# Both weight transposes of a head pair between the gate and up chunks, in two PSUM banks

**Profile.** One profiled execution on the slowest core, in us unless ns is written; L12 is line 12 of the kernel. 1 busy time (PEld: TensorE's weight loads), 2 busy tenths in 40 slices (PEclk: granted clock), 3 DMA queues, 4 the chain that ended last, 5 costly groups with the idle time before them and its releaser, 6 DMA issues.

```text
span 2313.4 us, 59543 instructions
## 1 busy us (share of the span) xinstructions
PE 2194.0 (95%) x18560; PEld 2075.0 (90%) x18560; DVE 1705.3 (74%) x5326; ACT 1322.1 (57%) x5147; POOL 797.3 (34%) x1189
## 2 busy tenths in 40 slices
PE   3699999999999999999999999999999999999997
PEld 3599999999999899999999999989999999999997
DVE  4477777777777777777777777777777777777765
ACT  2565555665555665555665555665555665555662
POOL 1433323333323333323333323333323333323322
PEclk9599999999999999999999999999999999999999
DMA  4211110011110011110011110011110011110000
GB/s 113 74 31 36 35 31 21 16 34 34 34 32 21 16 34 34 34 30 22 17 34 34 34 31 22 17 34 34 34 30 21 18 34 34 34 30 21 16 21 10
DMA packets 60803, 72.25 MB, mean 31 GB/s; under 512 B 14820, under 2 KB 46820, under 8 KB 60760
## 3 DMA queue, kind: packets, MB, share of 16 engines
q1 hardware_dynamic: 51544, 63.02, 10.2%
q0 software_dynamic: 9216, 8.69, 1.6%
HBM read 28.78 MB, written 8.55 MB: 16 GB/s over the span
## 4 chain that ended last, share of the span: by engine, by line
PE 55%; issue 13%; POOL 11%; DVE 10%; ACT 8%; DMA 2%; POOLq 0%; DVEq 0%; SPq 0%; ACTq 0%
PE ps L491 14%; PE ps L402 13%; PE ps L504 8%; PE ps L405 7%; ACT p L612 6%; PE ps L473 4%; POOL h L1085 4%; DVE nmx L828 3%; POOL h_lo L1143 3%; PE ps L450 2%; DVE xn L805 2%; PE ps L365 2%; PE ps L425 1%; PE ps L433 1%; ACT pT L619 1%
## 5 line engine op out<-in xcount | busy, mean ns | idle before, releaser
L1143 POOL TENSOR_TENSOR h_lo<-th,h_hi 128x348 fp32r<-128x348 f32 x384 | 366.0, 971 | 511.6 <-ACT h_hi L631 510.8
L612 ACT ACTIVATE p<-ps,nmx 87x87 f32<-87x87 f32 x1536 | 489.4, 337 | 43.4 <-DVE nmx L828 40.9
L473 PE MATMUL ps<-yT,w_hi 128*128 128x348 f32 x1536 | 494.3, 323 | 0.0
L473 PE MATMUL ps<-yT,w_rest 128*128 128x348 f32 x1536 | 369.2, 322 | 0.0
L491 PE MATMUL ps<-w_down,h_hi 128*116 128x384 f32 x1152 | 331.0, 343 | 0.0
L612 ACT ACTIVATION_READ_ACCUMULATOR p<-ps,nmx 87x1 f32 x1536 | 322.5, 210 | 0.0
L473 PE MATMUL ps<-yT,w_lo 128*128 128x348 f32 x768 | 278.8, 363 | 31.9 <-DVE th L850 29.8
L1085 POOL DMA_INDIRECT h<-in_x_dram,idx x96 | 126.4, 1317 | 478.7 <-issue 430.2
L473 PEld LDWEIGHTS ps<-yT,w_hi 128*128 128x128 f32 x1536 | 291.3, 190 | 0.0
L473 PEld LDWEIGHTS ps<-yT,w_rest 128*128 128x128 f32 x1536 | 268.9, 189 | 0.0
L491 PE MATMUL ps<-w_down,h_lo 128*116 128x256 f32 x1152 | 260.8, 281 | 0.0
(11 more groups left out here) (118 smaller groups left out, 4556.6 us busy)
## 6 DMA issues: line engine op xcount, KB each, us to landing
v<-vt SPq DMA_DIRECT2D x64, 240.0 KB
xt<-in_x_dram SPq DMA_DIRECT2D x32, 336.0 KB
v<-vt SPq DMA_DIRECT2D x64, 144.0 KB
out_dram<-acc SPq DMA_DIRECT2D x32, 252.0 KB
v<-vt SPq DMA_DIRECT2D x64, 48.0 KB
v<-vt SPq DMA_DIRECT2D x64, 39.0 KB
v<-vt SPq DMA_DIRECT2D x64, 30.0 KB
h<-in_x_dram,idx POOLq DMA_INDIRECT x96, 4.1
```

Source lines behind the costliest of these rows:

```text
L473: last = mm(dst, w[:, c0:c0 + 128], yT[:, xk, :], start=(k == 0), stop=(k == 4))
L612: af(p[:, u % 2, b, :], ps[0:KEEP, u % 2, b * KEEP:(b + 1) * KEEP], ACT.Exp, scale=-1.0, bias=nmx[:, u // 2 % 2, u % 2, b:b + 1], accum_ou ...
L1143: q.tensor_tensor(h_lo[:, c, :], th[:, c % 4, :], h_hi[:, c, :].bitcast(F32), ALU.subtract).then_inc(S["h_los"], 1)
```

**Timings so far.**

| | before |
|---|---|
| median of 3 runs | 2313.56 us (2313.51 to 2313.69) |
| the profiled execution, its time and its span | 2315.16 us, 2313.4 us |
| TensorE busy (matmuls) | 2194.0 us, 95% |
| VectorE busy | 1705.3 us, 74% |
| ScalarE busy | 1322.1 us, 57% |
| GpSimd busy | 797.3 us, 34% |
| granted TensorE clock, mean | 0.987 |

**Task.**

```python
x: (128, 125, 192) float32
def tok(x):                                   # token selection
    xn = layernorm(x) * gamma + beta
    _, idx = top_k(einsum('bnd,d->bn', xn, w) + b, 87)
    return take_along_axis(x, idx[..., None], axis=1)
def attn(x):                                  # 12 heads of 64
    q, k, v = split(x @ w_qkv)                # 192 -> 3 x 768
    p = softmax(q @ k.T * 64 ** -0.5)         # 87 x 87 per clip and head
    return (p @ v) @ w_out + b_out
def expert(x, gw, uw, dw):                    # 192 -> 384 -> 192
    return (silu(x @ gw) * (x @ uw)) @ dw
def ffn(x):
    w = top 2 of sigmoid(x @ router_w + routing_bias), divided by their sum
    return expert(x, shared) + sum(w[e] * expert(x, routed[e]) for e in 0..2)
h = tok(x)
h = h + attn(layernorm(h))
h = h + ffn(layernorm(h))
```

**Modification.** The two blocks of transposes of a pair stand together, after the round's even expert chunk; before, the first stood ahead of that chunk and the second behind it. The even unit's block goes to bank 3 and the odd one's to bank 2, so the wait for `out_features` of the pair before, and that for `f_idx`, move from `weigh_v` to the even block. The wait for the copy of the block before (`pte`) reaches two units back. `p` has four slots, so the exponentials wait for the transposes of four units back. On ScalarE both copies of transposed weights stand behind the even exponentials and the even tanh. The order of VectorE's instructions is the same.

```diff
-        p_v = sb("p", [128, 2 * HU * KEEP])
-        p = p_v[0:KEEP, :].rearrange("q (r a n) -> q r a n", r=2, a=HU)
+        p_v = sb("p", [128, 4 * HU * KEEP])
+        p = p_v[0:KEEP, :].rearrange("q (r a n) -> q r a n", r=4, a=HU)
...
-            def transpose_p(g, u):
+            def transpose_p(g, u, ranked):
                 wait(pe, S["pnm"], g, UNITS, u + 1)
-                if u > 0:
-                    wait(pe, S["pte"], g, UNITS, u)
+                if u == 0 and ranked:
+                    wait(pe, S["f_idx"], g + 1, 1, 1)
+                if u % 2 == 0 and u > 0:
+
+                    k = u // 2
+                    wait(pe, S["oev_a" if k % 2 else "oev_d"], g, OC // 2, (k + 1) // 2)
+                if u % 2 == 1 and u > 1:
+                    wait(pe, S["pte"], g, UNITS, u - 1)
                 for b in range(GB):
-                    last = mm(ps[0:KEEP, 2, b * KEEP:(b + 1) * KEEP], p[:, u % 2, b, :], ident[0:KEEP, 0:KEEP],
+                    last = mm(ps[0:KEEP, 3 - u % 2, b * KEEP:(b + 1) * KEEP], p[:, u % 4, b, :], ident[0:KEEP, 0:KEEP],
                               start=True, stop=True, is_transpose=True)
                 last.then_inc(S["t_pe"], 1)
...
-            def weigh_v(g, k, ranked=False):
+            def weigh_v(g, k):
 
                 wait(pe, S["pte"], g, UNITS, 2 * k + 2)
                 if k == 0:
                     wait(pe, S["ld_v"], g, 16 * V_MOVES, 16 * V_MOVES)
-                if k == 0 and ranked:
-                    wait(pe, S["f_idx"], g + 1, 1, 1)
-                if k > 0:
-
-                    wait(pe, S["oev_a" if k % 2 else "oev_d"], g, OC // 2, (k + 1) // 2)
...
-                    if attn and k >= 1:
-                        transpose_p(g, 2 * k - 2)
                     if ffn:
                         gate_up(g + -1, 2 * k, attn) if k < PH else down(g + -1, 0)
                         if k == PH:
                             down(g + -1, 1)
                     if attn and k >= 1:
-                        transpose_p(g, 2 * k - 1)
+                        transpose_p(g, 2 * k - 2, nxt)
+                        transpose_p(g, 2 * k - 1, nxt)
...
             def exponentials(g, u):
...
-                if u >= 2:
-                    wait(act, S["t_pe"], g, UNITS, u - 1)
+                if u >= 4:
+                    wait(act, S["t_pe"], g, UNITS, u - 3)
...
-                af(pT[:, u % 2, :, :], bank(2, KEEP, HU * KEEP).rearrange("q (a n) -> q a n", a=HU),
+                af(pT[:, u % 2, :, :], bank(3 - u % 2, KEEP, HU * KEEP).rearrange("q (a n) -> q a n", a=HU),
...
-                    if attn and k >= 1:
-                        copy_pT(g, 2 * k - 2)
                     if attn and k < PH:
                         exponentials(g, 2 * k)
                     if ffn and k < PH:
                         tanh_gate(g + -1, 2 * k)
                     if attn and k >= 1:
+                        copy_pT(g, 2 * k - 2)
                         copy_pT(g, 2 * k - 1)
                     if attn and k < PH:
                         exponentials(g, 2 * k + 1)
```

More of the change, by code:

```diff
@@ L531, in step @@
                     if attn and k >= 1:
-                        weigh_v(g, k - 1, nxt)
+                        weigh_v(g, k - 1)
                 if nxt:
@@ L608, in exponentials @@
                 wait(act, S["snmx"], g, PH, u // 2 + 1)
-                if u >= 2:
-                    wait(act, S["t_pe"], g, UNITS, u - 1)
+                if u >= 4:
+                    wait(act, S["t_pe"], g, UNITS, u - 3)
                 for b in range(GB):
-                    af(p[:, u % 2, b, :], ps[0:KEEP, u % 2, b * KEEP:(b + 1) * KEEP], ACT.Exp, scale=-1.0,
+                    af(p[:, u % 4, b, :], ps[0:KEEP, u % 2, b * KEEP:(b + 1) * KEEP], ACT.Exp, scale=-1.0,
                        bias=nmx[:, u // 2 % 2, u % 2, b:b + 1], accum_out=psum[:, u % 4, b:b + 1]).then_inc(S["sexp"], 1)
@@ L835, in normalise_weights @@
                 wait(dve, S["srec"], g, UNITS, u + 1)
-                v.tensor_tensor(p[:, u % 2, :, :], p[:, u % 2, :, :],
+                v.tensor_tensor(p[:, u % 4, :, :], p[:, u % 4, :, :],
                                 rsum[:, u % 4, :].unsqueeze(2).to_broadcast([KEEP, HU, KEEP]),
```

**Effect.** The kernel now needs 4.2% more time.

| | before | after |
|---|---|---|
| median | 2313.62 us (2313.51 to 2315.51) | 2409.65 us (2409.56 to 2413.85) |
| ratio to before, 95% interval | | 1.042 (1.0404 to 1.0435) |
| span of the profiled execution | 2313.4 us | 2412.1 us |
| mean granted TensorE clock | 0.987 | 0.974 |

A forecast was written before the change was run, and what follows sets the result against it. It took TensorE, busy 95% of the span, as the bound. Added waits and copies summed to 2.5 us in each of 31 steps, 77 us, taken as 73 us because other waits may hide some: 2387 us, range 2350 to 2408 us.

The forecast's parts named there:

- The two waits: TensorE in rounds 3 and 5, waiting for VectorE's copy of bank 3: next chunk starts 1.1 us later in each.
- The copies ahead of the odd exponentials: On ScalarE, both 0.46 us copies of transposed weights delay the odd exponentials: 0.1 to 0.2 us a round, 0.3 a step.
- the prediction's three terms: Each step: 1.1 us for round 3's wait, 1.1 for round 5's, 0.3 for ScalarE's copies; 2.5 us in all.
- The step that failed: TensorE over the whole kernel: mean granted clock given as 0.987, with no time added for a lower clock.
- The way to the other side: VectorE's copy does not end the wait; 15.0 us and part of 26.3 us of waits return: about 2290 us; faster 0.04.

**Why the prediction was right in direction and short in size.**

**The main cause.** The even block of transposes now writes bank 3, so TensorE waits in round 3 and in round 5 of every step until VectorE has copied the heads' output of the pair before out of it. That copy stands in VectorE's queue behind a row maximum and two gating operations, and in round 5 behind 2.19 us of normalising the next group as well. The product with v, late in the round, had never waited for it from 200 to 2100 us of the kernel before. In the changed kernel TensorE waits 125.1 us for it. With the two copies made by ScalarE a round earlier, and all else of the change kept, the kernel took 2310.7 us instead of 2409.65 (2313.6 before). With nothing of the change but this wait put into the kernel before, it took 2390.0 us. The waits make a step 2.21 us longer, 68.5 us in all, and the falls of TensorE's clock that go with them, nearly all at the wait of round 5, add the other 30 us. Part of what the move of the two copies gives back has nothing to do with the wait: in the kernel before it saved 18.7 us (2295.0 us).

**The two waits: right.** The prediction worked out from VectorE's rows (with 2 x 0.37 = 0.74 us for the two blocks, which it wrote as 0.75) that the odd expert chunk would start 1.1 us later in each of the two rounds. It started 1.10 us later in round 3 and 1.34 us later in round 5. The 0.2 us more in round 5 is VectorE's: its row maximum started 2.74 us after the scores (1112.51 - 1109.77) where it had been 2.54 us (1065.80 - 1063.26), since the scores came earlier by what round 4 had gained, while the exponentials that VectorE waited for did not.

**The copies ahead of the odd exponentials, for which the prediction added 0.3 us a step: not to be seen in the changed kernel.** Rounds 1 and 2 kept their 5.6 us, and round 4 even took 0.18 us less. A cost of this size is there when the waits are not: with the late copies on ScalarE in both kernels, the new order took 15.7 us more than the old one (2310.7 against 2295.0 us), about 0.5 us a step. There the next scores of rounds 3 and 4 begin 0.05 us after the odd exponentials, against 0.24 us in the old order, so what the prediction named is on the path; how much of the 15.7 us is its share, and how much the place of the blocks makes, is open. Together the prediction's three terms made 2.5 us a step, and at the full clock a step grew by 2.21 us (69.32 to 71.53): 68.5 us in 31 steps, against 77 us by its sum and the 73 us it took.

**The step that failed: that TensorE's clock stays as it was.** The prediction named the mean clock of 0.987 and then priced the added waits as idle time only. But the profiled span grew by 98.7 us, and the 30.2 us beyond the 68.5 lie in 13 longer steps. They go with the clock: the steps 1 to 30 have 15 stretches in which the granted clock falls from 1.00 to 0.50, 2.4 to 1.2 GHz, 71.7 us together, where the kernel before has none. In each of the 13 steps there is one in or up to 1.0 us behind the wait of round 5. A stretch of 3.4 us makes the step about 1.5 us longer and one of 6.8 us about 2.8 us longer; in one of these eight transposes took 1.45 us instead of 0.82. The other two stretches stand in round 2 of two steps, behind a wait for VectorE's gating. That round took 8.1 us in the kernel before and 9.2 and 9.4 us here. With only the wait of round 3 left, it took 9.1 us in the step where the clock fell and 8.1 us in the one where it did not, so this growth is the clock's too. The prediction put this term at nothing. Its 73 us and these 30 us would have made 2417 us: its other terms, 4.5 us too high, hid a little of what was missing, which is luck.

The Trainium skill, in "TensorE: Matmul & The Clock Gate", Part 1, says that a hardware block sets TensorE's clock by how busy the engine has recently been, and that it knows only a full and a half rate. The trace of the changed kernel agrees: the granted clock of its stretches is 1.00 or 0.50, and each fall in steps 1 to 30 comes inside a wait of TensorE or up to 1.0 us after its end.

**Which wait brings the clock down.** With the 1.5 us wait of round 3 alone the kernel took 2329.1 us, and the clock never fell behind that wait. With the 2.5 us wait of round 5 alone it took 2407.9 us, and the clock fell at that wait in 19 of 30 steps (counted in an execution of 2399.8 us). From the 2310.7 us without either, that is 18 us and 97 us; the two together make 99 us. The costs do not add up, because with both waits the clock fell at the wait of round 5 in fewer steps (13 of 30, against 19). Length alone does not decide it: with the wait put into the kernel before, round 5 waited only 1.8 us, and the clock fell behind it in 23 of 30 steps; and the kernel before has two waits of 2.2 and 2.3 us in round 2 without a fall. What else decides stays open.

**The way to the other side: it did not come.** It would have needed VectorE's copy not to end the wait, and the waits of 15.0 us for the copy of transposed weights and of 26.3 us for VectorE's gating, which TensorE had from 200 to 2100 us, to come back as time. VectorE's copy did end the wait. The 15.0 us went by the new order itself, since they stay away with the two late copies on ScalarE. The 26.3 us fell to 3.9 only because TensorE now waits earlier in the same rounds, and longer, for a copy that comes after the same gating: with the late copies on ScalarE they stand at 34.0 us.

**What to carry to other kernels.**

When a buffer changes hands earlier in an engine's order, look up who frees it and what stands ahead of that instruction in its own queue. Here a half-microsecond copy behind 1.8 us of other work in one round, and 3.9 us in another, held an almost full engine in every step. Moved to an engine that was busy only 54% of the span, which made it a round earlier, it took back all of the loss; 18.7 of the 99 us gained were to be had in the kernel before too. When such a wait is added to a TensorE that was almost never idle, price the clock as well, wait by wait: one of 1.5 us in each step brought no fall and cost 0.6 us a step, as it replaced other waits. One of 2.5 us cost about 1.7 times what it added to a step at the full clock (97 us against 1.8 us in each of 31 steps, 56 us). How often the clock falls could not be told from the length here, so such a price needs a wide range.

**What the runs showed of the hardware that was not expected.**

- The granted clock fell to 1.2 GHz in or up to 1.3 us behind round 5's waits of 2.4 to 2.5 us (13 and 19 of 30 steps) and of 1.8 to 2.0 us (23 of 30), but never behind those of 1.5 us in round 3.
- The fall is not the same in every step: with waits that were alike within 0.1 us, 13 of 30 steps were slowed at that wait in one kernel and 19 in another. Repeated runs still agree within 0.4% (2399.76 to 2408.82 us with the wait in round 5 alone).
- Taking two copies of 0.51 us a step off VectorE, which was busy only 74% of the span, made the kernel before 0.76% faster (2295.0 us). TensorE's waits for gating stayed at 25.3 us (26.3 before, 200 to 2100 us). What went was its wait of 0.55 us a step in round 5 for ScalarE's copy, which stood behind VectorE's normalising of the next group.
- One of these normalising operations (116 x 192) took 0.37 us, or 0.97 to 1.08 us where it ran for 0.88 or more of its time beside a GpSimd operation: two of the three in each of the steps 1 to 30 of the kernel before and of the changed one, at most one with the two copies on ScalarE. What slows them is not shown, and an average load of 74% shows nothing of it.
